# A layer of linear attention and a ternary feed-forward on eight cores: the norm's root by Ln and Exp, and the first feed-forward weights under the output projection

### What is the reference?

```python
# attention, D = 2048, 16 heads of 128, chunks along the sequence of 4096
q, k, v = proj(wq), proj(wk), proj(wv)
q = (q @ fq1_w.T + fq1_b) * (q @ fq2_w.T + fq2_b)      # k alike
o = inter + intra                                      # chunked causal linear attention
o = o * rsqrt(mean(o * o, axis=-1) + 1e-5) * norm_w    # one root per head and token
x = layernorm(x + o @ wo.T)
# feed-forward, hidden size 8192
xn = (x - mean(x)) / sqrt(var(x) + 1e-8)
s  = 127.0 / max(abs(xn))
xq = clip(round(s * xn), -128, 127) / s
p  = silu(xq @ sign(W_g).T) * (xq @ sign(W_u).T)
out = layernorm(x + p @ sign(W_d).T)
```

### Which lines change?

- The square root on ScalarE and the reciprocal on VectorE become Ln and Exp with scale -0.5, both on ScalarE, in place. Tables of ScalarE are loaded by hand, four times in the program.
- The last four chunks of the output projection's weights leave slot 2, which is free for the first item's load right behind them. ScalarE takes its four signs after tile 5, GpSimd makes its sums and those of the moving blocks of tiles 4 to 6.
- Tile 7 of the output projection first multiplies, in all four banks, the six chunks that lie in slots 0 and 1, so the next two loads are issued from there on.
- TensorE does the first and fourth products of items 0 and 1 (which need only tiles 0 to 3) ahead of the rest of both.
- For each tile, `bn_stats` and `bn_aggr` go: the residual's addition gives the row sum, and ScalarE squares the centred tile with a row sum, into the buffer that the quantized tile uses.

```diff
+P_AT[0] = [1, 5, 6, 2, 7, 8, 9]
+P_AT[1] = [3, 10, 11, 4, 12, 13, 14]
+        sqj = at("sqj", z_at, D, BF16)
...
-               raw1_at + 12288, raw1_at + 24576] + [sl_at + 28672 + 4096 * i for i in range(3)]
-        WO_PIECES = ((0, 3), (3, 3), (6, 2), (8, 2), (10, 2), (12, 1), (13, 3))
+               raw1_at + 12288, raw1_at + 24576, raw1_at + 28672, z_at + 4096, z_at + 8192]
+        WO_PIECES = ((0, 3), (3, 3), (6, 2), (8, 2), (10, 2), (12, 2), (14, 2))
...
+                if tt == 7:
+                    e.wait_ge(S["ua"], 24)
+                    for kt in range(6):
+                        for q in range(4):
+                            m = o_mm(tt, q, kt)
+                        if kt % 3 == 2:
+                            m.then_inc(S["wou"], 1)
...
+            gate_up(0, 0, (0, 3))
+            gate_up(1, 1, (0, 3))
+            gate_up(0, 0, (1, 2, 4, 5, 6))
+            gate_up(1, 1, (1, 2, 4, 5, 6))
+            for m in range(2, NI):
...
@@ norm, on VectorE
-                e.reciprocal(r[:, :], r[:, :]).then_inc(S["rc"], 1)
-                e.wait_ge(S["rc"], 4 * j + i + 1)
@@ the tiles, on VectorE
-                    e.tensor_tensor(a, PS[4 * (tt % 2) + q][:, :], a, op=ALU.add).then_inc(S["ua"], 1)
-                    e.wait_ge(S["ua"], 4 * tt + q + 1)
-                    e.bn_stats(C["bst"][:, q * 6:(q + 1) * 6], a).then_inc(S["ust"], 1)
-                    if q == 1 and tt >= 5:
-                        t_sums(tt - 5)
-                e.bn_aggr(C["mv"][:, :], C["bst"][:, :]).then_inc(S["mvd"], 1)
+                    e.scalar_tensor_tensor(a, PS[4 * (tt % 2) + q][:, :], 1.0, a, op0=ALU.mult,
+                                           op1=ALU.add,
+                                           accum_out=C["s4"][:, q:q + 1]).then_inc(S["ua"], 1)
+                e.reduce_sum(C["tsum"][:, :], C["s4"][:, :], axis=AX.X).then_inc(S["tsm"], 1)
...
-            for i in range(4):
-                ffn_sum(0, i)
@@ on ScalarE
+            e.preload_act_table_set("natural_log_exp_and_others")
...
-                e.activation(Z[f"rtb{i % 2}"][:, :], PS[4][:, :], AF.Sqrt,
-                             bias=C["eps5"][:, :]).then_inc(S["rt"], 1)
+                r = Z[f"rtb{i % 2}"]
+                e.activation(r[:, :], PS[4][:, :], AF.Ln, bias=C["eps5"][:, :]).then_inc(S["lg"], 1)
+                e.wait_ge(S["lg"], 4 * j + i + 1)
+                e.activation(r[:, :], r[:, :], AF.Exp, scale=-0.5).then_inc(S["rt"], 1)
...
+                if tt > 0:
+                    e.wait_ge(S["wv"], tt)
+                    e.wait_ge(S["xq0"], 16 * tt)
+                    e.wait_ge(S["xq1"], 16 * tt)
+                e.activation(sqj[:, :], acc_t(tt), AF.Square,
+                             accum_out=C["vs"][:, :]).then_inc(S["vsd"], 1)
...
+                if tt == 5:
+                    for i in range(4):
+                        sign(0, i)
             for i in range(4):
-                sign(0, i)
+                sign(1, i)
@@ on GpSimd
+                if i == 6:
+                    e.wait_ge(S["f2"], 160)
+                    e.wait_ge(S["vtl0"], 256)
+                    e.wait_ge(S["vtl1"], 256)
                 e.dma_start(out=wo_piece[i][:, :],
                             in_=W["woT"][:, k * D:(k + c) * D]).then_inc(S[f"wo{i}"], 16)
-            for m in range(NI):
-                if m < 3:
-                    e.wait_ge(S["och"], 32)
-                else:
-                    e.wait_ge(S["gp"], PEND[m - 3])
-                e.dma_start(out=sgn[m % 3][:, 0:4096],
-                            in_=W["wff"][m]).then_inc(S[f"wl{m % 3}"], 16)
+            def fload(m):
+                if m == 1 or m == 2:
+                    e.wait_ge(S["wou"], m)
+                elif m > 2:
+                    e.wait_ge(S["gp"], PEND[m - 3] if m > 4 else P_AT[m - 3][6])
+                e.dma_start(out=sgn[(m + 2) % 3][:, 0:4096],
+                            in_=W["wff"][m]).then_inc(S[f"wl{(m + 2) % 3}"], 16)
...
+            fload(0)
+            t_sums(0)
+            t_sums(1)
+            t = sgn[2]
+            e.wait_ge(S["sg"], 4)
...
+            e.tensor_tensor(blk(t, 6), blk(t, 1), blk(t, 5), op=ALU.subtract).then_inc(S["gs"], 1)
+            fload(1)
+            fload(2)
+            t_sums(2)
```

More of the change, by code:

```diff
@@ L92 @@
 PEND = PBASE[1:] + [_p]
+P_AT = [[b + 1 + k for k in range(14)] for b in PBASE]
+P_AT[0] = [1, 5, 6, 2, 7, 8, 9]
+P_AT[1] = [3, 10, 11, 4, 12, 13, 14]
 XBANK, YBANK, WBANK = (0, 1, 4, 5), (2, 6), (3, 7)
@@ L436, in _, with gate_up @@
             for tt in range(1, 8):
+                if tt == 7:
[5 more added lines that the diff above has]
+                            m.then_inc(S["wou"], 1)
                 for q in range(4):
-                    if tt >= 2:
+                    if 2 <= tt < 7:
                         e.wait_ge(S["ua"], 4 * (tt - 2) + q + 1)
-                    elif q == 0:
+                    elif tt == 1 and q == 0:
                         e.wait_ge(S["rt"], 32)
                         e.wait_ge(S["sp"], 64)
-                    for kt in range(16):
+                    for kt in range(6 if tt == 7 else 0, 16):
                         m = o_mm(tt, q, kt)
                     m.then_inc(S["och"], 1)
-            def gate_up(m, f):
-                s, x, y = sgn[m % 3], XBASE[m], YBASE[m]
+            def gate_up(m, f, order):
+                s, x, y = sgn[(m + 2) % 3], XBASE[m], YBASE[m]
                 xb, yb, wb = XBANK[x % 4], YBANK[y % 2], WBANK[y % 2]
-                for p in range(7):
+                for p in order:
                     if p == 0:
@@ L454, in gate_up @@
                         if m == 0:
+                            e.wait_ge(S["ua"], 28)
+                            e.wait_ge(S["xq0"], 64)
+                        if m == 1:
                             e.wait_ge(S["ua"], 32)
-                            e.wait_ge(S["xq0"], 64)
                         if x >= 4:
@@ L461, in gate_up @@
                         if m == 0:
-                            e.wait_ge(S["xt"], 13)
+                            e.wait_ge(S["ua"], 32)
+                            e.wait_ge(S["xt"], 12)
+                            e.wait_ge(S["xu"], 1)
                         if y >= 2:
@@ L468, in gate_up @@
                         if m == 0:
-                            e.wait_ge(S["xt"], 14)
+                            e.wait_ge(S["xu"], 2)
                     if p == 3:
@@ L478, in gate_up @@
                         if m == 0:
-                            e.wait_ge(S["xt"], 15)
+                            e.wait_ge(S["xu"], 3)
                     if p == 5:
@@ L552, in down @@
                         mm.then_inc(S["gp"], 1)
-            for m in range(NI):
+            gate_up(0, 0, (0, 3))
[3 more added lines that the diff above has]
+            for m in range(2, NI):
                 if ITEMS[m][0] == "G":
-                    gate_up(m, ITEMS[m][1])
+                    gate_up(m, ITEMS[m][1], range(7))
                 else:
@@ L776, in _ @@
                 unit(n)
[L779 to L791, removed]
             for tt in range(8):
@@ L798, in _ @@
                     a = acc_t(tt, q)
-                    e.tensor_tensor(a, PS[4 * (tt % 2) + q][:, :], a, op=ALU.add).then_inc(S["ua"], 1)
-                    e.wait_ge(S["ua"], 4 * tt + q + 1)
-                    e.bn_stats(C["bst"][:, q * 6:(q + 1) * 6], a).then_inc(S["ust"], 1)
-                    if q == 1 and tt >= 5:
-                        t_sums(tt - 5)
-                e.wait_ge(S["ust"], 4 * (tt + 1))
-                if tt > 0:
-                    e.wait_ge(S["sdv"], tt)
-                e.bn_aggr(C["mv"][:, :], C["bst"][:, :]).then_inc(S["mvd"], 1)
-                e.wait_ge(S["mvd"], tt + 1)
+                    e.scalar_tensor_tensor(a, PS[4 * (tt % 2) + q][:, :], 1.0, a, op0=ALU.mult,
+                                           op1=ALU.add,
+                                           accum_out=C["s4"][:, q:q + 1]).then_inc(S["ua"], 1)
+                e.wait_ge(S["ua"], 4 * (tt + 1))
+                e.reduce_sum(C["tsum"][:, :], C["s4"][:, :], axis=AX.X).then_inc(S["tsm"], 1)
+                e.wait_ge(S["tsm"], tt + 1)
                 if tt > 0:
                     e.wait_ge(S["dd"], tt)
-                e.tensor_scalar(C["negm"][:, :], C["mv"][:, 0:1], -1.0, None,
+                e.tensor_scalar(C["negm"][:, :], C["tsum"][:, :], -1.0 / D, None,
                                 op0=ALU.mult).then_inc(S["ngm"], 1)
+                e.wait_ge(S["dd"], tt + 1)
+                e.reduce_max(C["amax"][:, :], acc_t(tt), axis=AX.X,
+                             apply_absolute_value=True).then_inc(S["amx"], 1)
                 e.wait_ge(S["sdv"], tt + 1)
                 e.reciprocal(C["r1"][:, :], C["sd"][:, :]).then_inc(S["rr1"], 1)
+                e.wait_ge(S["amx"], tt + 1)
+                e.reciprocal(C["rmax"][:, :], C["amax"][:, :]).then_inc(S["rmx"], 1)
```

(71 more changed lines are left out.)

30 lines of the change are left out of this document (10 added, 20 removed), and 8 rows, old and new, of the table SEMS.

### What did one profiled run look like?

How to read it: one execution, slowest core, us unless ns; L and a number is a source line. 1 busy time by engine, 2 the same in 40 slices (tenths; PEclk the granted TensorE clock), 3 DMA queues, 4 the chain that set the end, 5 groups by cost and what they waited for, 6 DMA issues and landing times.

```text
span 2501.3 us, 39052 instructions; the slowest of 8 cores (2494.1 to 2501.3 us)
## 1 busy us (share of the span) xinstructions
PE 2308.2 (92%) x12929; PEld 1227.7 (49%) x12944; DVE 1537.6 (61%) x2402; ACT 910.4 (36%) x1267; POOL 129.1 (5%) x252
## 2 busy tenths in 40 slices
PE   3999999999999989967939999999999999999993
PEld 1444444444444444423414665746566574656663
DVE  3444644544468887847745666757666675766677
ACT  0222222222223333312245445454444545444443
POOL 2100000010000000000000000000000000000000
PEclk9999999999999999988969999999999999999997
DMA  8988898698765454584244444444444444444443
GB/s 128 156 135 127 130 146 141 112 154 134 128 115 83 87 85 85 95 141 135 40 79 85 85 85 87 89 91 90 85 85 85 87 91 92 86 85 85 86 84 135
DMA packets 187134, 258.50 MB, mean 103 GB/s; under 512 B 154176, under 2 KB 154304, under 8 KB 162624
## 3 DMA queue, kind: packets, MB, share of 16 engines
q0 software_dynamic: 34624, 201.48, 47.1%
q1 hardware_dynamic: 152320, 54.54, 10.9%
HBM read 411.31 MB, written 8.39 MB: 168 GB/s over the span
## 4 chain that ended last, share of the span: by engine, by line
PE 82%; DVE 8%; DMA 4%; issue 3%; ACT 1%; POOL 0%; DVEq 0%; SPq 0%; another core or an unknown queue 0%; ACTq 0%; POOLq 0%
PE ps L492 31%; PE ps L262 30%; PE ps L546 16%; DVE rtb L690 3%; DMA vtm<-vfm 2%; PE ps L291 2%; DMA slot<-wqkv 2%; PE ps L287 1%; DMA raw<-x 1%; PE ps L302 1%; DVE fbst L970 1%; DVE amax L823 1%; DVE acc L799 1%; ACT acc L1103 1%; DVE raw L693 0%
## 5 line engine op out<-in xcount | busy, mean ns | idle before, releaser
L262 PE MATMUL ps<-raw,slot 128*128 128x512 f16 x2304 | 535.9, 381 | 25.7 <-DMA raw<-xT 25.1
L492 PE MATMUL ps<-raw,sgn 128*128 128x512 f16 x2048 | 464.6, 380 | 44.5 <-ACT sgn L1092 44.5
L1092 ACT ACTIVATE sgn<-sgn 128x1024 bf16<-128x1024 bf16 x384 | 386.5, 1048 | 169.1 <-DMA sgn<-wff 169.1
L262 PE MATMUL ps<-xsum,slot 128*128 128x512 f16 x1728 | 405.7, 380 | 26.1 <-DVE kq L627 14.4
L262 PEld LDWEIGHTS ps<-raw,slot 128*128 128x128 f16 x2304 | 221.4, 98 | 283.4 <-issue 34.4
L492 PE MATMUL ps<-xsum,sgn 128*128 128x512 f16 x1536 | 353.5, 380 | 0.6 <-ACT ptp L1131 0.6
L492 PEld LDWEIGHTS ps<-raw,sgn 128*128 128x128 bf16 x2048 | 200.7, 98 | 282.8 <-issue 46.6
L866 DVE TENSOR_TENSOR sgn<-sgn 128x1024 bf16<-128x1024 bf16 x384 | 262.2, 683 | 85.3 <-ACT sgn L1092 85.1
L946 DVE TENSOR_TENSOR acc<-ps,acc 128x512 f32<-128x512 f32 x448 | 290.9, 684 | 18.2 <-PE ps L546 14.7
L262 PEld LDWEIGHTS ps<-xsum,slot 128*128 128x128 f16 x1728 | 164.2, 98 | 219.9 <-issue 37.6
L546 PE MATMUL ps<-sgn,p 128*128 128x256 bf16 x2048 | 239.3, 274 | 2.0 <-DVE p L877 2.0
(11 more groups left out here) (107 smaller groups left out, 1781.1 us busy)
## 6 DMA issues: line engine op xcount, KB each, us to landing
sgn<-wff POOLq DMA_DIRECT2D x96, 1024.0 KB, 8.5
slot<-wqkv POOLq DMA_DIRECT2D x72, 1024.0 KB, 10.5
raw<-xT POOLq DMA_DIRECT2D x64, 256.0 KB, 12.7
acc<-xres SPq DMA_DIRECT2D x8, 1024.0 KB, 15.0
out<-acc SPq DMA_DIRECT2D x8, 1024.0 KB, 3.9
wop<-woT POOLq DMA_DIRECT2D x3, 1536.0 KB, 15.8
wop<-woT POOLq DMA_DIRECT2D x3, 1024.0 KB, 20.1
ktm<-k SPq DMA_TRANSPOSE x32, 4.7
```

The source lines that it names most:

```text
L262: m = e.matmul(PS[bank][:, :], s[:, so + k * 128:so + (k + 1) * 128], xm[:, k * 512:(k + 1) * 512], start=(k == 0 and FRESH[p]), stop=(k = ...
L492: mm = e.matmul(PS[bank][:, :], s[:, so + k * 128:so + (k + 1) * 128], xm[:, k * 512:(k + 1) * 512], start=(k == 0 and FRESH[p]), stop=(k ...
L1092: e.sign(t, t).then_inc(S["sg"], 1)
```

### How fast was the old version?

| what | us |
|---|---|
| measured, median of 3 runs (lowest to highest) | 2534.3 (2504.5 to 2877.6) |
| the profiled execution, its own time | 2503.0 |
| its span on the slowest core, core 4 | 2501.3 |
| spans of the 8 cores | 2494.1 to 2501.3 |
| TensorE busy on core 4 | 2308.2 (92%) |
| VectorE busy | 1537.6 (61%) |
| ScalarE busy | 910.4 (36%) |
| GpSimd busy | 129.1 (5%) |

### What was expected?

The prediction took TensorE to bound the kernel, so only its idle time could be won: 18 + 9 + 4 + 24 = 55 us, from about 2504 to 2449 us. It predicted 2450 us, range 2425 to 2485.

### Did it help?

Run time went down by 2.7%.

The changed kernel took 2447.2 us, the median of 4 runs (2438.4 to 2469.0), beside 2526.8 us for the kernel before on the same chips; the ratio is 0.9734 with a 95% interval of 0.9671 to 0.9797, so 2.7% faster. The ratio is of the executions in which no die ran slow (one of the kernel before, which did, took 2877.6 us). The forecast was 2450 us, within 2425 to 2485.

The account below looks back on a forecast made before the run.

Parts of the forecast that it names:

- Own heads: In the own heads, reciprocals leave VectorE for ScalarE; 18 of TensorE's 29 us of waits on VectorE come back.
- the third of the waits held back for new ones: In the own heads, only 18 of 29 us expected back, with ScalarE taking 32 more passes of about 0.7 us.
- Tail: Last heads: four steps of about 4.2 us lose 3.35 each, gain 0.8, about 9 us; earlier last transposes about 4 us.
- Turn: Between projection and feed-forward, most of VectorE's lag goes; of 44.5 us idle about 20 stay, 24 us back.
- The terms of the turn: After the projection, block work resumes about 24 us later, early products fill 7, leaving 17, about 20 with VectorE's remaining lag.
- The loads of items 1 and 2: Between projection and feed-forward, GpSimd's sums may delay these loads; counted within the 24 us back, without its own size.
- The other side: Slow GpSimd sums delay item 1 and keep the whole gap, Ln and Exp delay own-head evictions: 2520 us; slower 0.03.

### Why was the prediction right, and where its terms were off?

The kernel became faster because TensorE's idle time shrank in three places. The main cause is that the reciprocal left VectorE, which evicts for TensorE (takes its results out of PSUM, so that the bank can be used again): it gave 29.1 of 64 us in the own heads (the 24 units of attention that belong to the core's own tokens), 382.2 to 353.1 us. With Ln and Exp in place of square root and reciprocal, and nothing else changed, that stage took 353.1 us; with all else changed and the root as before, 382.3. The second is the turn from the last projection matmul to the first of the feed-forward's third item, 70.3 to 47.6 us, all but about 1 us of it without the root. The third is the tail of the last pair of heads, in which no block products are left to cover waits, 65.9 to 54.1 us, half from the root and half from the rest (6.2 us each when done alone). That the measured 2447.2 us lie so near the forecast 2450 is in part luck: the forecast took 55 us off 2504, the stages gave 64, and the measured median holds executions with some 20 to 30 us lost elsewhere, while the median core of the profiled one took 2433.6.

- **Own heads, forecast 18 of 29 us of waits back.** Right in kind, sized too low: 29.1 us. The 29 us of waits were misread, as 3.7 of them lie in the tail; the stage held 25.3 (12.0 for evictions, 13.3 for the norm's multiplication), and none is left. Ln and Exp together took 0.69 + 0.63 us on ScalarE, which had room (144 us busy of 353 afterwards). The stage gained 3.8 us more than its waits, and TensorE's busy time in it fell by as much, 355.9 to 352.2 us: behind each of the 25 waits one matmul is recorded without the next one's overlap (about 0.38 us, against 0.22 when eight follow each other), which is an estimate of 25 x 0.16 = 4 us. The term that was mis-sized is the third of the waits held back for new ones; none appeared. VectorE's load alone is enough for two thirds of the loss: with 28 reciprocals of 3.34 us added to the changed kernel, whose result nothing awaited, the stage took 372.9 us, 19.8 of the 29.1 back, as evictions stood behind them. That the other 9.3 us are the norm's own chain fits the waits but was not tested by itself.
- **Tail, forecast 9 us from the root and 4 from the transposes' loads.** The sum, 13, was near the 11.8 measured, by luck, as both terms were off. A step of the chain went from 4.18 to 2.83 us, 1.35 each and not the 2.55 forecast (four of which make 10.2, not 9): while the reciprocal ran, square, mean and root of the next half head had run beside it, and those now make up the chain. The root alone gave 6.2 us. The rest of the change gave 6.2 us as well, where 4 were forecast; in one core TensorE's wait for the last transposes fell from 15.4 to 9.9 us.
- **Turn, forecast 24 us back, measured 22.7.** The reason given, VectorE's lag, holds: the mean of the last tile was known 31.4 us behind the projection before and 2.2 us behind it after. With four statistics passes per tile put back beside the new sums it was known 15.3 us behind, and the turn rose from 47.6 to 55.8 us. The larger part of the lag was the block sums: in the kernel before, twelve of them and VectorE's waits for their transposes (13.0 us) stood ahead of the last tile's mean. Some 1 us of the 22.7 is the clock's (an estimate): TensorE resumed at the lower level (granted clock 0.50, 1.2 GHz) in both kernels, and its first matmuls there took 2.6 us longer than at full clock before the change (24 in 8.1 us) and 1.4 after it (16 in 5.06, against 3.62).
- **The terms of the turn.** Forecast was that TensorE would resume item 0 about 24 us behind the projection, that early products would fill 7 us of that, leaving 17, and that 3 more would be lost to VectorE's lag. On one core item 0 resumed 25.7 us behind it, 17.4 us of idle time were left, and 2.9 us more were lost, though to ScalarE's evictions of the early products and not to VectorE's lag. What the forecast didn't count is that item 0's first product fills time in plain order too and that the early products cost something: with both items in plain order the turn was only 2.3 us longer, not 7. The last tile's chain, from its mean to its block sums, grew from 13.0 to 22.6 us, which the forecast's 24 had room for, as it allowed slow transposes. Of these 9.6 us, 3.5 are two VectorE passes beside GpSimd's sums (1.29 to 3.93 us and 0.75 to 1.64), and 5.6 are the transposes beside the two weight loads (VectorE idle for them 4.6 and 10.2 us). With the loads issued ahead of most of GpSimd's sums the wait was 4.6 us again, and the turn 45.6.
- **The loads of items 1 and 2** were to start under the projection. They start 7.7 us after it, later than before the change (0.5 us), as GpSimd issues them behind its sums. The forecast named this danger and gave it no size of its own; it cost about 2 us. More was not to be had by issuing them earlier: ScalarE, which makes the signs, isn't free, and with the last of them issued 8.1 us before the projection's end, the transposes of the tile before took some 9 us instead of 5.4 at most, and ScalarE's squaring pass waited about 4 us for them.
- **Not forecast:** the end shrank by 1.6 us. A table load of 1.28 us stood between the first output tile's statistics and their root; loaded by hand, it lies behind the last feed-forward activation, in idle time. That is 1.3 of the 1.6 us; the rest is not explained. The Trainium skill, ScalarE: Activation LUTs, section What ACT_TABLE_LOAD costs, states about 1283 ns for the load, which the trace shows to the digit, and about 1380 ns for a drain with it; the 1.6 us won are less than both together and don't show the drain.
- **The other side**, GpSimd slow and the gap kept, ScalarE delaying evictions, 2520 us: the first half occurred in kind (GpSimd's sums took 2.1 to 3.1 us each and slowed VectorE), not in size. The second did not: TensorE had no wait left in the own heads.

What stays open: how the 22.7 us of the turn divide between the statistics, the block sums that left VectorE and the first item's early load and signs. The statistics were tested by themselves; the other two weren't. The trace of the kernel before bounds the last: its signs were ready at 1290.0 us and the last tile's block sums began at 1290.0 too, so by this trace early signs alone would have freed little more than the first product.

### What carries over to other kernels?

Where one engine evicts for TensorE in order, a long instruction on it costs TensorE time even if no one waits for its result; look for the longest instruction on that engine and for an idle one that can do it in two short ones. Work moved to a slower engine to clear a path should not stand ahead of what that engine issues: here GpSimd's sums held back two loads and slowed VectorE beside them. And before early work is counted as filling a gap, ask what it waits for itself, what ready work stands behind it in the queue, and who must evict its results.

### What did the runs show of the hardware?

- A reciprocal of 128x512 f32 takes VectorE 3.34 us, a multiplication with two operands of that size 0.75; Ln and Exp of it take ScalarE 0.69 and 0.63 us. No table load came between the two functions. The Trainium skill, ScalarE: Activation LUTs, section Table sets, says that one set holds both; the traces agree.
- GpSimd and VectorE slowed each other, depending on the operation. Beside GpSimd's sums of 128x1024 f16 (2.1 us each alone, up to 3.1 together) VectorE's pass from SBUF to SBUF over 128x2048 went from 1.29 to 3.93 us, and the 16-bit one from 0.75 to 1.64; in the same kernel's first tiles, ahead of GpSimd's sums, both kept 1.29 and 0.75. The maximum over the same tile stayed at 2.29 us and the addition from PSUM at 0.69. The Trainium skill, GPSIMD Engine Reference, section Specifications, says that the two share SBUF interfaces, with contention for VectorE instructions in a 2-port performance mode or with two SBUF inputs. The passes that slowed have one SBUF source and an SBUF destination; that the reduction and the PSUM addition kept their time fits this.
- The granted clock was 0.81, a third level beside 1.00 and 0.50, through the projection in 2 cores of the kernel with Ln and Exp as its only change, 6 of the changed kernel with the old root, 6 of that with reciprocals added and 2 of that with statistics added. It came in pairs of neighbouring cores (0 and 1; 0 to 5; 0 to 3, 6 and 7; 4 and 5) 4 to 11 us into the projection, and again for 18 to 36 us at the start of the feed-forward. Two cores of one run in the same stretch of it, first core 0, then core 7; the columns are window, length, busy time of PE, PEld, DVE, ACT and POOL, granted clock, DMA share, GB/s:

```profile
1175.00:1185.00 10.00, 10.00 (x40) 4.13 (x38) 6.60 (x17) 3.95 (x5) 0.00 (x0) 0.81 0.28 53
```

```profile
1177.00:1187.00 10.00, 10.00 (x49) 4.48 (x47) 7.07 (x16) 6.01 (x4) 0.00 (x0) 1.00 0.28 54
```

TensorE is busy throughout in both and does 40 matmuls in 10 us in one, 49 in the other. The projection so takes 117 us instead of 97, of which the turn gives back 3 in the kernels with the new tiles, 13 in the kernel with Ln and Exp alone and 9 in the one with statistics added, where VectorE was behind. The Trainium skill, TensorE: Matmul & The Clock Gate, section Seeing it yourself, names a level of 13/16 from a peak-current limiter that takes a whole die; the level agrees, but in the first of these kernels only cores 0 and 1 of a die showed it. Why it came in these four profiled runs and in no core of the other four isn't settled. The kernel need not decide it: in one execution of the kernel before, two cores took 2509.6 and 2515.2 us at a mean granted clock of 0.965 and 0.964 and another 2490.0 at 0.973; in one of the changed kernel four cores took 2445.7 to 2460.3 us at 0.969 to 0.971 and another 2429.7 at 0.981. In which stage these lost their time isn't on record.
